# A two-image conv, attention, Mamba and MoE kernel: where the scan's diagonals, skip term, x_proj and one LayerNorm are computed

### What is the reference?

```python
t = _to_tokens(x)                                  # 1024 tokens of 128 channels per image
t = t + _L1_attn_ref(_ln_t(t), ...)                # LN, then _core below
t = t + _L1_ffn_ref(_ln_t(t), ...)                 # LN, gate, experts

def _mamba(x, in_proj_w, conv_w, conv_b, x_proj_w, dt_proj_w, dt_proj_b, A_log, Dvec, out_proj_w):
    xz = x @ in_proj_w.T
    xs, z = jnp.split(xz, 2, axis=-1)              # 256 channels each
    ...                                            # causal conv of 4 taps
    xs = jax.nn.silu(xs)
    dbc = xs @ x_proj_w.T                          # 16 of dt, 16 of B, 16 of C
    dt = jax.nn.softplus(dbc[..., :DT_RANK] @ dt_proj_w.T + dt_proj_b)
    Bm = dbc[..., DT_RANK:DT_RANK + D_STATE]
    Cm = dbc[..., DT_RANK + D_STATE:]
    A = -jnp.exp(A_log)
    dA = jnp.exp(dt[..., None] * A)
    dBu = dt[..., None] * Bm[:, :, None, :] * xs[..., None]
    ...                                            # h[l] = dA[l] * h[l-1] + dBu[l]
    y = jnp.einsum('blds,bls->bld', hs, Cm) + xs * Dvec
    y = y * jax.nn.silu(z)
    return y @ out_proj_w.T

def _core(x, ...):                                 # LN once more, then both directions
    y_fwd = _mamba(xn, *fp)
    y_bwd = jnp.flip(_mamba(jnp.flip(xn, 1), *bp), 1)
    return y_fwd + y_bwd + x
```

### Which lines change?

The 14 diagonals built inside each scan move from VectorE (one instruction each) to ScalarE (16 instructions of 128x64 each, a Copy of sum_w with a column of bt as scale). The skip term leaves TensorE: VectorE adds it where it takes a finished block out of PSUM, and the product with the gate follows for all blocks at the scan's end. x_proj's matrix has 64 columns instead of 112, and the two halves of the tokens go to the two halves of one PSUM bank, which one ScalarE copy takes out. The second image's last LN before its Mamba block, with its add into y, stands in steps 22 to 27 of the first scan instead of between the scans.

```diff
...
 TILE_ROWS = 32
-XROWS = 3 * TILE_ROWS + RANK
...
 EXPERTS, EBLK = 8, 2
...
-    between = [("ln3 centered", 1), ("ln3 rstd", 1), ("out_proj", 0), ("project 0", 1), ("ln5 centered", 0), ("conv 0", 1),
+    between = [("pads", 1), ("out_proj", 0), ("project 0", 1), ("ln5 centered", 0), ("conv 0", 1),
...
         qkv_t, fc1_t = w_head[:, H_QKV:H_QKV + 3, :], w_head[:, H_FC1:H_FC1 + HID, :]
...
+        diag = [[t.rearrange("p (s j t) -> p s j t", s=SPP, j=TJ) for t in (a(6), a(7), a(18), a(19), diag_w[:], x_in[i][:])]
+                for i in range(IMAGES)]
         da = a(24, NDA * N).rearrange("p (n t) -> p n t", n=NDA)
...
+        xn = x_in
         xs = [a(24, N + 8), a(29, N + 8)]
-        dtr = [a(28), a(31)]
+        dtr = [a(28, HALF), a(31, HALF)]
         x1 = a(15)
         sq3, lg3, rstd3, rstd2 = (a(j).rearrange("p (f t) -> p f t", f=HALVES) for j in (12, 13, 14, 16))

...
         g3 = a(16).rearrange("p (k t e f) -> p k t e f", k=2, t=TILES, e=EXPERTS)
+        ln_w = w_head[:].rearrange("p k c -> p (k c)")[:, 0:3 * HALF].rearrange("p (k t) -> p k t", k=3)
         cwb = w_head[:].rearrange("p k c -> p (k c)")[:, 0:NW * HALF].rearrange("p (k t) -> p k t", k=NW)
...
         xt_psum, xt_ready = sem("xt_psum", DIRS * BLK), sem("xt_ready", DIRS * BLK)
         dtt_psum, ut_ready = sem("dtt_psum", DIRS * BLK), sem("ut_ready", DIRS * BLK)
...
         ub_ready = sem("ub_ready", UNITS_S)
         da_ready, h_scanned = sem("da_ready", UNITS_S), sem("h_scanned", UNITS_S)
...

-        def diagonal(engine, n):
-
-            k, at, _ = BUILDS[n]
-            d, _, pr = at_step(k)
-            return engine.tensor_tensor(diag[at], sum_w[:].unsqueeze(1).unsqueeze(1).to_broadcast([128, SPP, TJ, CG]),
-                                        bt[:, d, SPP * pr:SPP * pr + SPP, :].unsqueeze(3).to_broadcast([128, SPP, TJ, CG]), ALU.mult)
...
-            for r in range(4):
+            for r in range(2):
                 at = TILE_ROWS * r
                 sp.dma_start(xp_t[:, :, :, at:at + RANK], w["x_proj"][:, :, :, 3 * BC:3 * BC + RANK]).then_inc(late, 16)
-                if r < 3:
...
                     sp.dma_start(dt_b[rows, :, :, i], w["vec"][CG * i:CG * i + CG, V_DTB:V_D].rearrange("p (d b) -> p d b", d=DIRS)).then_inc(late, 16)
             for r in range(4):
                 for j in range(SPP):
-                    i = r // HALVES
+                    i = r % SPP
...
                         sp.wait_ge(cwt_ready, signal(cwt_ready, img, HALVES))
...

-                sp.wait_ge(dtr_ready, signal(dtr_ready, img, HALVES * d + HALVES))
-                sp.dma_start(bc_dram[img, d, 0:STATES], dtr[d][RANK:RANK + STATES, :]).then_inc(bc_stored, 16)
-                sp.dma_start(bc_dram[img, d, STATES:BC], dtr[d][TILE_ROWS + RANK:TILE_ROWS + RANK + STATES, :]).then_inc(bc_stored, 16)
+                sp.wait_ge(dtr_ready, signal(dtr_ready, img, d + 1))
+                for hf in range(HALVES):
+                    for r in range(2):
+                        at = CG * hf + TILE_ROWS * r + RANK
...
-                if img:
-
-                    pe.wait_ge(y_summed, signal(y_summed, img))
-                    pe.wait_ge(h_scanned, signal(h_scanned, img))
                 centered(y[img], (4, 5), cen["ln3"])
+
+            def early_ln3(k):
+
+                for hf, at in enumerate(LN3_AT):
+                    if k == at:
+                        pe.wait_ge(heads[1].t_ready, HALVES)
+                        pe.wait_ge(xn_ready, signal(xn_ready, 1, hf))
+                        pe.matmul(ps[:, 6, :], center[:], half(y[1], hf), start=True, stop=True).then_inc(cen["ln3"], 1)
+                    if k == at + 1:
+                        pe.wait_ge(sqd["ln3"], signal(sqd["ln3"], 1, hf + 1))
+                        pe.wait_ge(log2, signal(log2, 1, hf))
+                        pe.matmul(ps[:, 7, :], mean_w[:], ln_w[:, 0, :], start=True, stop=True).then_inc(var["ln3"], 1)

             def ln3_rstd(img, k):
                 pe.wait_ge(bias2_done, 1)
@@ -735,11 +741,15 @@
                 def stage(img, k):
                     pe.wait_ge(xn_ready, signal(xn_ready, img, HALVES))
                     pe.wait_ge(scaled, 3)
+                    if img and d == 0:
...
                     for b in range(BLK):
                         for hf in range(HALVES):
                             if d:
                                 pe.wait_ge(sz_ready, signal(sz_ready, img, (1 + img) * BLK * HALVES))
...
                 return stage

...
-                    if d:
-                        pe.wait_ge(dtr_ready, signal(dtr_ready, img, HALVES))
-                    for hf in range(HALVES):
-                        for b in range(BLK):
-                            mm = pe.matmul(ps[0:XROWS, 4 + hf, :], xp_t[:, d, b, :], half(xc[d][:, b, :], hf), start=(b == 0), stop=(b == BLK - 1))
-                        mm.then_inc(xp_psum, 1)
+                    for b in range(BLK):
+                        for hf in range(HALVES):
+                            mm = pe.matmul(ps[CG * hf:CG * hf + XROWS, 4 + d, :], xp_t[:, d, b, :], half(xc[d][:, b, :], hf),
+                                           start=(b == 0), stop=(b == BLK - 1))
+                    mm.then_inc(xp_psum, 1)
                 return stage

             def gates(d):
...
                         for hf in range(HALVES):
-                            r = HALVES * i + hf
+                            r = SPP * hf + i
                             rows = slice(TILE_ROWS * r, TILE_ROWS * r + RANK)
...
                     pe.wait_ge(dt_ready, signal(dt_ready, img, SPP * (n + 1)))
                     for j in range(TJ):
...
-                            mm = pe.matmul(out[CG * s:CG * s + CG, :], ut[d][rows, b, j, CG * i:CG * i + CG], diag[SLOT_OF[k]][rows, s, j, :],
+                            mm = pe.matmul(out[CG * s:CG * s + CG, :], ut[d][rows, b, j, CG * i:CG * i + CG], diag[img][SLOT_OF[k]][rows, s, j, :],
                                            start=True, stop=True, tile_position=(CG * r, CG * s))
                 mm.then_inc(ub_ready, 1)

-            def open_sum(img, k, halves):
-
-                d, b, _ = at_step(k)
-                if k == 0:
-                    pe.wait_ge(skip_done, 1)
-                    pe.wait_ge(dt_ready, signal(dt_ready, img, SP))
-                else:
-                    pe.wait_ge(yz_ready, signal(yz_ready, img, k // PAIRS_S))
-                for hf in halves:
-                    pe.matmul(ps[:, Y_BANK + hf, :], skip[:, d, b, :], half(xc[d][:, b, :], hf), start=True, stop=False)
-
             def sum_states(img, k, hf):
                 if first_of_block(k):
-                    open_sum(img, k, (hf,))
+                    if k:
+                        pe.wait_ge(y_taken, signal(y_taken, img, k // PAIRS_S))
+                    else:
+                        pe.wait_ge(dt_ready, signal(dt_ready, img, SP))
                 if k == STEPS - 1:
                     pe.wait_ge(hc_ready, signal(hc_ready, img, SPP * k + 1))
                     pe.wait_ge(hc_last, signal(hc_last, img, 1))
@@ -879,7 +880,7 @@
                     pe.wait_ge(hc_ready, signal(hc_ready, img, SPP * (k + 1)))
                 for i in range(SPP):
                     mm = pe.matmul(ps[CG * i:CG * i + CG, Y_BANK + hf, :], sum_w[:], half(hb[:, unit(k, i) % NHB, :], hf),
-                                   start=False, stop=first_of_block(k + 1))
+                                   start=first_of_block(k), stop=first_of_block(k + 1))
                 if hf == HALVES - 1:
                     mm.then_inc(y_summed, 1)

@@ -893,6 +894,8 @@
                         drive(img, k + 1, i)
                     if k >= 1:
                         sum_states(img, k - 1, i)
+                if img == 0:
+                    early_ln3(k)
                 for i in e_steps(img, k):
...
@@ -1130,9 +1133,8 @@
             def x_proj(d):
                 def stage(img, k):
                     act.wait_ge(tx_ready, signal(tx_ready, img, HALVES))
-                    for hf in range(HALVES):
-                        act.wait_ge(xp_psum, signal(xp_psum, img, HALVES * d + hf + 1))
-                        act.activation(half(dtr[d], hf)[0:XROWS, :], ps[0:XROWS, 4 + hf, :], ACT.Copy).then_inc(dtr_ready, 1)
+                    act.wait_ge(xp_psum, signal(xp_psum, img, d + 1))
+                    act.activation(dtr[d], ps[:, 4 + d, :], ACT.Copy).then_inc(dtr_ready, 1)
                 return stage

...
+            def diagonal(img, n):
+
+                k, at, freed = BUILDS[n]
+                d, _, pr = at_step(k)
+                act.wait_ge(ub_ready, signal(ub_ready, img, unit(freed, 1) + 1))
+                act.wait_ge(bt_loaded, signal(bt_loaded, img, 16 * DIRS))
+                for s in range(SPP):
+                    for j in range(TJ):
+                        ins = act.activation(diag[img][at][:, s, j, :], sum_w[:], ACT.Copy, scale=bt[:, d, SPP * pr + s, j:j + 1])
```

(106 more changed lines are left out.)

32 lines of the change are left out of this document (17 added, 15 removed).

### What does the profiler show before the change?

One profiled execution on the slowest core, in us unless ns is written; L12 is line 12 of the kernel. 1 busy time (PEld: TensorE's weight loads), 2 busy tenths in 40 slices (PEclk: granted clock), 3 DMA queues, 4 the chain that ended last, 5 costly groups with the idle time before them and its releaser, 6 DMA issues. The chain is left out here.

```text
span 772.4 us, 22049 instructions; the slowest of 8 cores (746.0 to 772.4 us)
## 1 busy us (share of the span) xinstructions
PE 662.6 (86%) x10104; PEld 341.0 (44%) x10104; DVE 507.4 (66%) x400; ACT 352.5 (46%) x416; POOL 431.0 (56%) x208
## 2 busy tenths in 40 slices
PE   6869799987798977879797879888798998979998
PEld 3734444324554543444342564444444444344443
DVE  1487611472888899988856578879988678140443
ACT  3424472664644443344176564424454746243332
POOL 0485100105499798988610079979999989335000
PEclk9777787886899999999999889989999999989999
DMA  6400000004024233343200144333323432012221
GB/s 156 116 0 2 1 0 1 0 3 73 29 87 112 85 110 85 86 112 84 57 1 0 38 83 110 93 98 92 98 78 95 106 98 70 26 42 72 83 73 61
DMA packets 31983, 50.49 MB, mean 65 GB/s; under 512 B 16610, under 2 KB 17778, under 8 KB 31890
## 3 DMA queue, kind: packets, MB, share of 16 engines
q1 hardware_dynamic: 31890, 49.08, 23.6%
HBM read 47.43 MB, written 1.64 MB: 64 GB/s over the span
## 5 line engine op out<-in xcount | busy, mean ns | idle before, releaser
L1596 POOL TENSOR_TENSOR arena<-arena 128x1024 f32<-128x1024 f32 x126 | 319.8, 2565 | 36.3 <-DVE arena L1403 31.0
L1403 DVE TENSOR_TENSOR_SCAN arena<-arena,ps 128x1024 f32<-128x1024 f32 x128 | 284.6, 2268 | 34.4 <-PE ps L857 20.1
L1176 ACT ACTIVATE arena<-arena,a_neg 128x1024 f32<-128x1024 f32 x128 | 144.2, 1146 | 151.5 <-DVE arena L1403 151.4
L881 PE MATMUL ps<-arena,sum_w 128*64 128x512 f32 x512 | 139.7, 627 | 9.8 <-POOL arena L1596 7.5
L857 PEld LDWEIGHTS ps<-arena 64*64 64x64 f32 x5120 | 85.2, 139 | 88.2 <-DVE arena L1403 63.4
L857 PE MATMUL ps<-arena 64*64 64x64 f32 x5120 | 96.2, 226 | 28.1 <-DVE arena L1403 23.2
L1209 ACT ACTIVATE arena<-ps,vec 128x512 f32<-128x512 f32 x64 | 43.8, 687 | 114.2 <-PE ps L954 114.2
L954 PE MATMUL ps<-x_in,w 128*128 128x512 f32 x128 | 67.3, 614 | 6.2 <-ACT arena L1209 6.2
L1607 POOL TENSOR_TENSOR arena<-arena,w_head 128x512 f32<-128x512 f32 x32 | 42.9, 1340 | 41.9 <-ACT arena L1209 41.2
L968 PE MATMUL ps<-arena,w 128*128 128x512 f32 x128 | 64.1, 601 | 0.0
L458 POOL TENSOR_TENSOR arena<-sum_w,bt 128x1024 f32<-128x1024 f32 x8 | 15.0, 1900 | 86.9 <-DMA bt<-bc_dram 86.9
(11 more groups left out here) (150 smaller groups left out, 768.6 us busy)
## 6 DMA issues: line engine op xcount, KB each, us to landing
arena<-bc_dram SPq DMA_DIRECT2D x128, 256.0 KB, 4.0
w_head<-cw_dram SPq DMA_DIRECT2D x32, 256.0 KB, 3.4
x_in<-in_x SPq DMA_DIRECT2D x2, 512.0 KB, 6.1
w<-in_W SPq DMA_DIRECT2D x1, 1024.0 KB
out<-y SPq DMA_DIRECT2D x4, 256.0 KB, 2.9
w_mamba<-in_mamba SPq DMA_DIRECT2D x1, 768.0 KB
w_head<-in_head SPq DMA_DIRECT2D x1, 576.0 KB, 6.5
bc_dram<-arena SPq DMA_DIRECT2D x8, 64.0 KB, 3.4
```

Of the source, the lines that this page charges most:

```text
L881: mm = pe.matmul(ps[CG * i:CG * i + CG, Y_BANK + hf, :], sum_w[:], half(hb[:, unit(k, i) % NHB, :], hf), start=False, stop=first_of_block( ...
L1176: act.activation(da[:, unit(k, i) % NDA, :], dt[d][:, SPP * b + i, :], ACT.Exp, scale=a_neg[:, d, SPP * b + i, pr:pr + 1]).then_inc(da_rea ...
L1403: dve.tensor_tensor_scan(hb[:, n % NHB, :], da[:, n % NDA, :], u_banks(i), 0.0, ALU.mult, ALU.add).then_inc(h_scanned, 1)
L1596: pool.tensor_tensor(hb[:, n % NHB, :], hb[:, n % NHB, :], cb[:, k % NC, :], ALU.mult).then_inc(hc_ready, 1)
```

### How long did it take before?

| | before |
|---|---|
| launches | 774.14 us (770.64 to 774.54) |
| profiled execution, its own time | 774.13 us |
| its span on the slowest core | 772.4 us |
| busy PE, DVE, ACT, POOL | 662.6, 507.4, 352.5, 431.0 us |
| steps of scan 1, of scan 2 | 201.9 to 382 us, 454.3 to 652 us |
| DVE scan of one unit (L1403) | 128 of 2.27 us |
| POOL product with C (L1596) | 126, median 2.367 us, mean 2.565 us |
| POOL weighing of an expert step (L1607) | 32, 16 of them in scan 2, 1.34 us |
| ACT decay of one unit (L1176) | 128 of 1.146 us |
| ACT table load (L1188), gelu of an expert step (L1209) | 1.283 us, 0.687 us |
| DVE build of a diagonal (L458) | 28, most of 1.2 to 1.6 us |
| PE skip matmuls (L870) | 32, 23.0 us busy |
| gating at a scan's end (L1409) | 1.22 us |

### What happened to the run time?

The kernel now needs 1.1% more time.

The change makes the kernel slower: 782.39 us (median of 4, 781.45 to 783.79) against 774.34 us (770.64 to 774.78), a ratio of 1.0109 with a 95% interval of 1.0077 to 1.0141: 1.1%, clear of the scatter. The forecast was 757 us. In many launches, of every kernel but the last two of the experiments, two or more cores enter the first scan 14 to 19 us later than the others (launches of the kernel before took 771 to 777 us with such cores and 754 to 763 us without), so stages are compared within a core, and medians are taken over the eight cores of a profiled execution. From its first scan to its end the median core took 583.8 us, against 568.1 us before: 15.7 us more. The launches show only 8 us, since the slowest core enters that scan 5.7 us earlier than before and loses 13.0 us behind its start.

The account below looks back on a forecast made before the run. VectorE was taken to bound the diagonal-building steps, GpSimd at about 4.8 us once builds left. Terms -12 - 4 - 6 - 2 + 3 - 1.5 + 2.6 gave -20 us, 17 kept: 757 us, range 742 to 774 us.

Parts of the forecast that it names:

- The size of a diagonal on ScalarE: In building steps: sixteen small activations take about 2.3 us, with two decays 4.5 us a step, just under 4.8 us.
- Beside the experts: Scan 2 from step 16: two steps cost ScalarE some 14 us against GpSimd's 12.2 us; scan 2 gains only 4 us.
- VectorE bound the building steps: Scan 1: VectorE sets 5.72 us a building step, GpSimd's products about 4.8 us without the build; 12 us gained.
- The rival in the prediction: Small activations take 0.25 us each; ScalarE bounds steps at 6.2 us, 8 us with experts; about 780 us; slower: 0.12.
- The early LN: GpSimd adds and VectorE work cost scan 1 3 us; between the scans only 1.5 us is saved.
- Skip term and late gating: Skip matmuls, mostly beside other work, give back 2 us; separate gating adds 1.3 us at each scan's end.
- x_proj: Its narrower matmuls save up to 13 us of TensorE, about 6 us of it in stretches that wait for it.

Follow-up runs that it names:

- the last two of the experiments: Changed against the kernel after with VectorE building diagonals beside the experts: last LN back between the scans, 740.19 us; skip term back on TensorE, 750.4 us.

### Why was the prediction wrong?

The kernel went from 774.34 us to 782.39 us where 757 us was forecast. The main cause of the measured loss is that ScalarE builds eight diagonals of 3.9 us in steps 16 to 29 of the second scan, where it also handles the expert steps: that half of the scan went from 106.7 to 127.9 us. With these eight alone back on VectorE it took 108.5 us and the kernel 761.5 us (beside a kernel before of 774.8 us); with all in-scan diagonals moved in the kernel before and nothing else changed, it took 133.3 us and the kernel 787.6 us. From the first scan to the end the median core took 568.1 us before, 583.8 us after, 561.2 us without the eight diagonals on ScalarE, and 581.7 us with nothing but the diagonals moved.

- **The size of a diagonal on ScalarE (failed).** The prediction took sixteen 128x64 activations as 2.3 us, from one such instruction whose follower started 0.15 us later (its own working gives 2.4 to 2.5 us). Sixteen in a row took 3.92 us, 0.245 us each, though each lasts 0.335 us. The instruction that it was read from has no per-partition operand and lasts 0.26 us; the ones that build a diagonal take their scale from a column of bt. The Trainium skill, in "ScalarE: Activation LUTs", section "What ACT_TABLE_LOAD costs", gives 280 ns plus 0.833 ns a column with a pointer operand and an overlap of about 93 ns back to back, an estimate of 0.24 us for 64 columns and 3.8 us for sixteen; each pointer operand accounts for some 93 ns of it. The trace agrees, with 0.335 us, 0.245 us and 3.92 us.
- **Beside the experts (failed, and this one decides).** The prediction added up ScalarE's busy time of two steps, 14 us, compared it with GpSimd's 12.2 us and expected scan 2 to gain 4 us; its own terms add up to 13.1 us. With 3.9 us a diagonal they give an estimate of 16.4 us, against 13.3 us that two steps took before (106.7 us for sixteen). Four of the eight pairs of steps build diagonals, so such a sum accounts for 12 us of the 21.2 us lost, about what was left of the loss (10.4 us) once the diagonal stood ahead of the expert steps. It misses the rest: ScalarE was 74% busy in this half. Its queue waits for the experts' matmul, which stands behind the step's other matmuls on TensorE, and what stands behind that wait comes late: the table load, the diagonal, and then the decays that VectorE needs. Putting the same diagonal ahead of the expert steps gave back 10.8 of the 19.4 us that the diagonals' place and work cost; the other 8.6 us are the work. Scan 2 as a whole grew by 12 us (128.1 + 81.6 against 106.7 + 91.0 on the slowest cores).
- **VectorE bound the building steps (right in kind).** The prediction read a building step as VectorE's: two scans and a build in 5.72 us, without a pause. In the first sixteen steps, without experts or LN, the change gained 8.4 us in scan 1 and 9.0 us in scan 2; moving the diagonals alone gave 5.7 and 5.5 us. Twelve microseconds for all of scan 1 was too much: with the diagonals alone its second half gained 1.8 us. GpSimd was as full in the building steps looked at (277 to 297 us): its products took 2.93 us each beside VectorE's builds, 5.9 us for two, and 2.34 us each without them in the kernel after. The prediction put this relief of GpSimd at nothing; its 4.8 us for two products is what they take without builds beside them. No run separates the two reliefs.
- **The rival in the prediction (right in price, in part by luck in the end).** It named 4 us a diagonal and 780 us, and 3.92 us and 782.39 us were measured. It put the loss in all building steps at 6.2 us a step, though; where there are no experts the steps still gained, because ScalarE runs ahead by the two steps of decays that the buffers hold: the early building steps took 4.75 us instead of 5.72 us, and only the later ones 5.90 us.
- **The early LN (too small).** Forecast were +3 us in the scan and -1.5 us between. With VectorE building beside the experts and the LN put back between the scans, the scan's second half was 5.3 us shorter, the stretch between the scans no longer (2.4 us shorter, within its scatter), and the median core 4.6 us faster from the first scan on; that kernel took 740.19 us, 0.9772 of the kernel before. Between the scans the LN's matmuls had filled the place where TensorE now pauses for 3.83 us. On seven of eight cores out_proj then took 8.86 to 10.15 us instead of 7.13 us, at a granted clock of 0.50 for 6 us on the slowest core.
- **Skip term and late gating (both too small).** Forecast were -2 and +2.6 us. With the skip term back on TensorE the four scan stages were 9.1 us longer and the stretches around them 6.2 us shorter, with a median core 1.8 us slower from the first scan on, less than the scatter between cores. That the net came near the forecast +0.6 us is luck: two errors nearly cancel.
- **x_proj (not isolated).** The prediction took 13 us of TensorE as the most it could save. On the slowest core TensorE's busy time for it went from 21.6 us in 32 matmuls to 12.3 us, but the 21.6 us were the highest of the eight cores; the median core went from 17.2 to about 12.3 us, 5 us less. Leaving out the pairs of cores that enter scan 1 some 15 us later than the others, the median core entered it at 178.7 us instead of 182.6 us, so some 4 us of the forecast 6 are seen ahead of the first scan, together with the rest of what the change moves there. No run took it back alone.

### What carries over to other kernels?

Before work is moved to the engine with the lowest busy share, ask what it waits for in that very stage, and whether something that others need stands behind that wait in its queue; the same work ahead of the wait cost about half as much. Time a run of small instructions by rows with the same kinds of operands, a per-partition scale included. And when work is taken out of a stretch in order to shorten it, look at what TensorE does there instead: here, behind an empty 3.83 us, out_proj took 1.7 to 3.0 us longer on seven of eight cores.

### What did the runs show of the hardware?

- A 128x64 Copy with a per-partition scale on ScalarE lasts 0.335 us and starts every 0.245 us in a run of sixteen; eight Copies of 256 columns without such an operand last 0.407 us each and start every 0.32 us.
- A table load took 1.28 us, and the next instruction began right behind it (561.31 to 562.61 in the first timeline). The Trainium skill, in "ScalarE: Activation LUTs", section "Rules for kernel authors", budgets about 2.7 us for every switch to a different set; here the traced 1.28 us decides.
- A pause of 3.83 us on TensorE was followed by 6 us at a granted clock of 0.50 (1.2 GHz) on the slowest core; with matmuls in the pause out_proj ran at a granted clock of 1.00, the 2.4 GHz level, and with a pause of 1.31 us it took 7.13 us as well. The same 3.83 us were not followed by a fall on one core of eight. The Trainium skill, in "TensorE: Matmul & The Clock Gate", section "What's actually happening", says that the clock depends on how busy the array has been lately; the traces agree.
- Where products of two SBUF tensors on VectorE and work of GpSimd run side by side, both take longer. Timelines of after, at the end of scan 1, where GpSimd is idle, and at the end of scan 2, where it is not:

```profile
370.50 3.48 DVE L1460 TENSOR_TENSOR arena<-arena 128x1024 f32<-128x1024 f32 x3
```

```profile
658.09 7.80 DVE L1460 TENSOR_TENSOR arena<-arena 128x1024 f32<-128x1024 f32 x3
```

```profile
661.49 3.32 POOL L1650 TENSOR_TENSOR arena<-arena 128x1024 f32<-128x1024 f32 x1
```

Three gating products took 3.48 us in the first place and 7.80 us in the second, and GpSimd's product beside them 3.32 us, where its mean is 2.38 us. In the first scan of the kernel before, beside VectorE's builds, the same product took 2.93 us in a row of seven; after, without builds, 2.34 us in a row of six.
